# Products that nobody reads in TensorE's idle stretches of a three-stage mixer and feed-forward kernel

### What does this kernel compute?

```python
mod = silu(c) @ w_mod                       # sa, ca, ga, sb, cb, gb: rows of 512
h = layernorm(x) * (1 + ca) + sa
zxbcdt = h @ in_proj_w.T                    # 2048 x 2320
xBC = silu(conv4(xBC)); dt = softplus(dt + dt_bias)
y = chunked state-space scan (16 heads of 64, state 128)
y = rmsnorm(y * silu(z)) * norm_w
x = x + ga * (y @ out_proj_w.T)
h = layernorm(x) * (1 + cb) + sb
h = silu(h @ w_gate) * (h @ w_up)           # 2048 x 2048
h = keep the 2 largest of every 4 (h)
x = x + gb * (h @ w_down)
```

### What does the change do?

A helper issues products of a 128x128 float32 tile of ones with itself into a PSUM bank whose contents are not read before they are overwritten. It is called in nine places of TensorE's stream in straight code, ahead of waits, and once after each of three of the first four turned tiles. Nothing waits for these products by a semaphore of their own, and nothing else is changed. The rest of the diff passes `ones` to the last stage and moves the wait for the constants ahead of the first of these products.

```diff
+def keep_running(pe, bank, ones, n):
+
+    for _ in range(n):
+        pe.matmul(bank[:, 0:P], ones[:, :], ones[:, :], start=True, stop=True)
+
@@ project_stage, TensorE
+                pe.wait_ge(sem("const_made"), 5)
+                keep_running(pe, acc_bank[3], ones, 28)
                 pe.wait_ge(sem("c_wide"), 1)
                 mod_row(0)
                 mod_row(1)
-                pe.wait_ge(sem("const_made"), 5)
                 turn_row(0, 0)
                 turn_row(1, 1)
                 for i in range(TT):
                     turn(0, i)
+                    keep_running(pe, acc_bank[3], ones, (0, 12, 4, 20)[i])
                 block_body(0, True, 0, first=True)
                 with pe.Fori(1, NB - 1) as b:
                     block_body(b, True, b % 2)
                 block_body(NB - 1, False, (NB - 1) % 2)
+                keep_running(pe, mod_bank, ones, 20)
@@ scan_stage, TensorE
+                keep_running(pe, y_pair[:, 1, :], ones, 16)
                 segments(0, 0, range(4))
+                keep_running(pe, y_pair[:, 1, :], ones, 6)
                 cb(0, 0)
                 turn_x(0, 0, True)
                 turn_b(0, 0)
+                keep_running(pe, y_pair[:, 1, :], ones, 8)
                 over_chunks(pe, body)
+                keep_running(pe, seg_bank[0], ones, 10)
                 turn_x1(NCH - 2, 0)
+                keep_running(pe, seg_bank[0], ones, 14)
                 pe.wait_ge(sem("off_scaled"), NCH)
                 project_out(NCH - 1, 1, False)
+                keep_running(pe, seg_bank[0], ones, 40)
                 pe.wait_ge(sem("g_made"), NCH - 1)
                 turn_x1(NCH - 1, 1)
@@ ffn_stage, TensorE
                 pe.sem_inc(sem("down_ready"), DOWN0)
+                keep_running(pe, down_bank[3], ones, 20)
                 gate_up(0, 0, 0)
```

More of the change, by code:

```diff
@@ L152, in build @@
                        modcol, dt, mx, gT_h, gT_l, raw, w_gu)
-        ffn_stage(nc, sem, sb, ps, w_gu, w_down, x1_dram, gT_dram, out, modrow, gT_h, gT_l, raw)
+        ffn_stage(nc, sem, sb, ps, w_gu, w_down, x1_dram, gT_dram, out, modrow, gT_h, gT_l, raw, ones)
 def tile_statistics(dve, sem, tag, blk, x_tiles, stats, mv, idle):
@@ L1336, in _, with ffn_stage @@
                 turn_b(0, 0)
+                keep_running(pe, y_pair[:, 1, :], ones, 8)
                 over_chunks(pe, body)
+                keep_running(pe, seg_bank[0], ones, 10)
                 turn_x1(NCH - 2, 0)
+                keep_running(pe, seg_bank[0], ones, 14)
                 pe.wait_ge(sem("off_scaled"), NCH)
                 project_out(NCH - 1, 1, False)
+                keep_running(pe, seg_bank[0], ones, 40)
                 pe.wait_ge(sem("g_made"), NCH - 1)
                 turn_x1(NCH - 1, 1)
-def ffn_stage(nc, sem, sb0, ps, w_gu, w_down, x1_dram, gT_dram, out, modrow, gT_h, gT_l, raw):
+def ffn_stage(nc, sem, sb0, ps, w_gu, w_down, x1_dram, gT_dram, out, modrow, gT_h, gT_l, raw, ones):
     with ExitStack() as st:
```

### What did one profiled run look like?

How to read it: one execution, slowest core, us unless ns; L and a number is a source line. 1 busy time by engine, 2 the same in 40 slices (tenths; PEclk the granted TensorE clock), 3 DMA queues, 4 the chain that set the end, 5 groups by cost and what they waited for, 6 DMA issues and landing times. The chain is left out here.

```text
span 1091.3 us, 14917 instructions
## 1 busy us (share of the span) xinstructions
PE 1032.4 (95%) x4881; PEld 814.2 (75%) x4881; DVE 735.0 (67%) x1137; ACT 436.7 (40%) x803; POOL 127.8 (12%) x179
## 2 busy tenths in 40 slices
PE   5999999999699999999768999999999999999998
PEld 2767788887476776677557888888888888888886
DVE  3782948586478777877545757476784758757466
ACT  3442434355466667666343322333231322322221
POOL 1100040000233443342200000000000000000000
PEclk9899999999799999999979999999999999999999
DMA  5763254314334434433850203011251500202001
GB/s 169 238 191 99 59 155 137 113 30 135 140 107 164 140 125 144 163 126 107 277 214 20 78 0 116 0 58 57 77 192 77 175 17 22 93 0 96 0 1 78
DMA packets 74495, 114.26 MB, mean 105 GB/s; under 512 B 5088, under 2 KB 46048, under 8 KB 74464
## 3 DMA queue, kind: packets, MB, share of 16 engines
q1 hardware_dynamic: 65632, 87.66, 24.6%
q0 software_dynamic: 8832, 26.22, 7.2%
HBM read 78.20 MB, written 35.65 MB: 104 GB/s over the span
## 5 line engine op out<-in xcount | busy, mean ns | idle before, releaser
L79 PE MATMUL ps<-gT_h,gu_h 128*128 128x512 f32 x512 | 201.0, 393 | 10.3 <-DVE gu_l L1482 6.8
L80 PE MATMUL ps<-gT_l,gu_h 128*128 128x512 f32 x512 | 200.5, 392 | 0.0
L81 PE MATMUL ps<-gT_h,gu_l 128*128 128x512 f32 x512 | 200.4, 391 | 0.0
L1550 DVE TENSOR_TENSOR hid<-sg,ps 128x512 f32<-128x512 f32 x64 | 43.8, 686 | 144.1 <-PE ps L81 95.9
L79 PE MATMUL ps<-hT_h,win_h 128*128 128x512 f32 (+1 forms) x304 | 124.2, 409 | 3.4 <-DVE hT_l L211 2.9
L80 PE MATMUL ps<-hT_l,win_h 128*128 128x512 f32 (+1 forms) x304 | 121.5, 400 | 0.0
L79 PEld LDWEIGHTS ps<-gT_h,gu_h 128*128 128x128 f32 x512 | 97.0, 190 | 31.4 <-issue 7.1
L81 PE MATMUL ps<-hT_h,win_l 128*128 128x512 f32 (+1 forms) x304 | 120.3, 396 | 0.0
L81 PEld LDWEIGHTS ps<-gT_h,gu_l 128*128 128x128 f32 x512 | 96.9, 189 | 20.3
L80 PEld LDWEIGHTS ps<-gT_l,gu_h 128*128 128x128 f32 x512 | 97.1, 190 | 20.1
L1468 ACT ACTIVATE hs_h<-hid 128x512 fp32r<-128x512 f32 x64 | 39.6, 630 | 169.1 <-DVE hid L1527 92.9
(11 more groups left out here) (188 smaller groups left out, 1750.6 us busy)
## 6 DMA issues: line engine op xcount, KB each, us to landing
xz_scratch<-stage SPq DMA_DIRECT2D x72, 256.0 KB, 2.3
ffn_raw<-w_gu SPq DMA_DIRECT2D x32, 512.0 KB, 3.2
xz<-xz_scratch SPq DMA_DIRECT2D x16, 640.0 KB, 4.4
xz<-xz_scratch SPq DMA_DIRECT2D x16, 512.0 KB, 3.6
ffn_raw<-w_down SPq DMA_DIRECT2D x16, 512.0 KB, 4.2
win_raw<-w_in SPq DMA_DIRECT2D x8, 580.0 KB, 5.1
xblk<-x POOLq DMA_DIRECT2D x4, 1024.0 KB, 7.5
wm<-w_mod POOLq DMA_DIRECT2D x4, 1024.0 KB, 6.2
```

The costliest lines, as they stand in the source:

```text
L79: pe.matmul(out, lh, rh, start=(start and i == 0), stop=False)
L80: pe.matmul(out, lh, rl, start=False, stop=False)
L81: last = pe.matmul(out, ll, rh, start=False, stop=(stop and i == n - 1))
L1550: dve.tensor_tensor(hid[:, j, :], sg[:, j % 2, :], up_bank[j % 2], ALU.mult)\
```

### How long did it take before?

| | before |
|---|---|
| median of 3 runs | 1093.41 us (1093.28 to 1095.24) |
| the profiled execution, its own time | 1092.92 us |
| span of the profile | 1091.3 us |
| TensorE (PE) busy | 1032.4 us, 95% |
| VectorE (DVE) busy | 735.0 us, 67% |
| ScalarE (ACT) busy | 436.7 us, 40% |

### Did it help?

Run time went up by 0.74%.

The changed kernel took 1101.14 us (median of 5 runs, 1101.12 to 1105.55), the kernel before 1094.19 us beside it (1093.28 to 1097.49). The ratio is 1.0074, with a 95% interval of 1.005 to 1.0097: slower by some 7 us.

The account below looks back on a forecast made before the run. TensorE waits on other engines, then starts at half clock; added products cost whatever outlasts their gaps. Head 0, first seam +1.5, second seam +4 gave about +5 us: 1098 us, range 1089 to 1102.

Parts of the forecast that it names:

- the head: 28 products at the start, 20 ahead of the projection: turns about 1 us later, projection regains some 2.5 us; sum about 0.
- the first seam: 20 products around the barrier, 30 more after: next stage 0.7 us late, full clock returns about 4.5 us; sum +1.5.
- the second seam: 40 products ahead of the scan's last turn and 20 behind the barrier, with small clock gains: sum +4 us.
- Price of one product: One added product, a 128-column quarter of a 512-column float32 product: about 0.21 to 0.25 us at full clock, twice at half.
- The 40 products: Ahead of the scan's last turn: 9.2 us against a 4.16 us gap, +5 us, less 0.5 for turning fast.
- The 10 and 14 products: Second seam, ahead of the 40: the projection ahead of the last turn was to gain 0.3 us.
- The 20 products of the feed-forward stage: Behind the second seam's barrier: 4.6 us where some 2.6 are free, giving back about 1.8 us of slow products.
- The way to the other side: Products of ones cost 0.11 us, fillers fit all gaps, clock gives back some 7 us: 1086 us; any speedup had 0.17.

### Why was the prediction right in its direction and too small in one term?

**The main cause.** The change is slower by 0.74% (ratio 1.005 to 1.0097, 1101.14 us against 1094.19) because the added products outlast the gaps that they were put into. Two places hold most of it: 40 products, 9.1 us long, in a gap of 4.2 us ahead of the last turn of the scan, and 20 products at the start of the feed-forward stage, 7.1 us long where some 2.6 us were free. Without the 40 alone the kernel took 1097.78 us, without the 20 alone 1098.79 us, without both 1096.34 us, a ratio of 1.0012 (0.9994 to 1.0029) to the kernel before. With half as many products at every place it took 1089.7 us, 0.9963 (0.9946 to 0.9981) of it: the idea has a gain, and the counts lost it.

The forecast was 1098 us against 1093.41, so +4.6 us, as a sum of three places: 0 at the head, +1.5 at the first seam, +4 at the second. Its own terms come to more: those of the second seam (+5, -0.5, -0.3, and 4.6 less 2.6 less 1.8) add up to 4.4, and all of them to 5.9 us.

**Price of one product: held.** The prediction took 0.21 to 0.25 us at full clock, from the float32 products of 512 columns in the trace before. The 40 took 9.09 us, so 0.23 us each. The Trainium skill, FP8 and Floating Point Precision, section TensorE Precision Notes, has true float32 make four passes through the array; the traces agree in size, as a float32 product of 512 columns takes two starts 0.43 us apart, 0.86 us, and a float32r one of the same shape starts every 0.23 us, a ratio of 3.7.

**The head: its sum held, its way did not.** The prediction had turns about 1 us later and a late start of the projection cancel against some 2.5 us of regained clock, sum 0. The 28 products ended at 10.8 us, but the modulation rows then ran in 7.03 us instead of 10.03 and the turns came only 0.2 to 0.3 us late (23.01 us instead of 22.68). The projection began 1.05 us late (29.24 against 28.19 us) and regained 2.6 us, so that its 51st product was 1.55 us early (41.34 against 42.89). Most of that gain went into a wait for ScalarE's `xraw`, which grew from 0.55 to 1.55 us at 52 us; the last product of the stage started at 272.20 us against 272.11. In four other executions, with the same instructions up to there, it started at 271.67 to 273.31 us: the first 28 products took 8.1 to 9.4 us, as their rate doubled at 5.9 us in the one and at 8.7 us in the other. So the head came out between 0.4 us early and 1.2 us late, and a sum of 0 was in part luck.

**The first seam: held.** It was put at +1.5 us up to a product of the first chunk at 288.96 us, for 20 products around the barrier and 30 behind it. That product came at 290.45 us, 1.5 us late, of which the head had 0.1; as it ran at full clock (1.98 us instead of 2.42), 1.0 us was left at the turning of the next chunk. The scan stage itself started 1.2 us late (277.32 against 276.08 us) and not 0.7. A kernel with only the head's and the first seam's products took 1095.4 us in the median of its faster runs, against 1093.1 us in those of the kernel before, so 2.3 us; its trace has 1.2 us from the head and 1.0 from this seam.

**The 40 products: held.** They were put at +5 us less 0.5 us for the faster turn. In the trace the stage was 4.1 us late ahead of the second seam and 8.6 us late at the last turn, so this cost 4.5 us; 0.5 us came back as the turn ran at full clock (0.60 us instead of 1.09 us). The 10 and 14 products ahead of it were put at -0.3 us and came to -0.1: the stage was 4.1 us late at 532.72 us, ahead of them, and 4.0 us at 547.05 us, at the last product of the output projection.

**The 20 products of the feed-forward stage: here the step failed.** The prediction priced them at full clock, 4.6 us against 2.6 us free behind the barrier, and set 1.8 us of regained clock against the excess, +0.2 us in all. TensorE idled 4.36 us at the barrier just ahead of them, and the granted clock was 0.50 in the stretch that followed:

```profile
561.20:564.00 2.80, 2.80 (x13) 2.80 (x14) 1.92 (x2) 2.75 (x3) 0.92 (x2) 0.50 0.28 105
```

So they took 7.10 us, and the first real product came 7.0 us into the stage instead of 2.6: +4.5 us, less 1.9 us regained, +2.6 us. Taking them away gave 2.4 us back. The 40 products ahead of the barrier did not keep the clock up across it, and the 20 behind it paid for the slow clock themselves, with work that is worth nothing. This term, +0.2 us forecast and +2.6 us in the trace, is the difference between the 4.6 us forecast and the 7.0 us between the medians. The first seam and the 40 came out some 0.5 us each below their terms, which about makes up for the 1.3 us that the forecast's rounding had dropped.

**The way to the other side did not occur.** It needed a product of ones at 0.11 us. But it named the right condition: with half as many products the total in each gap is what that price would have given, and that kernel was faster by 0.37%, some 4 us where this way had 7.

**The clock at new places is not the cause.** In the profiled execution the clock also fell at 296 us and at 525 us, which cost 1.6 and 1.5 us and which the trace before does not have. With the second seam's products alone, and nothing added before 530 us, both drops were there; with the 40 and the 20 away, in an execution of 1094.87 us, neither was. They come and go between executions, behind waits of 3.0 and 2.1 us that all these kernels have. They fit the two groups, some 4 us apart, into which the runs fall, of the kernel before as well: 13 of 19 runs from 1091.8 to 1094.1 us with a mean granted clock of 0.978 to 0.981, and 6 from 1097.2 to 1097.9 with 0.975. Where in those six the clock was lower is not shown, as no such execution of the kernel before was traced. The Trainium skill, TensorE: Matmul & The Clock Gate, Part 1: The HAM clock gate, says that the monitor's window runs freely and that one kernel can therefore show different amounts of slow work from run to run. What these traces show agrees: the same 3 us at 296 us had a granted clock of 0.59 in one execution and of 1.00 in another.

**The sum.** 12.0 us between the two profiled spans are, but for rounding, 0.1 for the head, 1.0 for the first seam, 1.6 and 1.5 for the two drops, 4.0 for the 40 products (4.5 less 0.5), 4.5 less 1.9 for the 20, and 1.3 for a longer half-clock stretch behind a wait of 3.54 us, which both kernels have. It ends at 593.81 us in the kernel before and at 604.48 us in the changed one; 3 us from some 3 us behind it, in this order:

```profile
597.00:600.00 3.00, 3.00 (x14) 2.46 (x13) 0.00 (x0) 1.63 (x3) 0.00 (x0) 0.99 0.00 0
...
608.00:611.00 3.00, 3.00 (x9) 2.33 (x8) 0.00 (x0) 1.00 (x2) 0.00 (x0) 0.57 0.00 0
```

Without the two drops and this stretch 7.6 us are left, near the 7.0 us between the medians. Three of the five runs of the changed kernel took 1101.1 us with a mean granted clock of 0.995, and the profiled one 1104.87 us with 0.990. That the stretch at 604 us was shorter in those three is likely by these means, and not shown.

### What carries over to other kernels?

Products that only keep TensorE's clock up must end before the real operands are ready: count the gap from the row's idle time, divide by the measured duration of the very product used at the clock that will hold there, and stay below it, since an engine that works in order turned the excess into delay here (4.5 us for the 40). Do not put them behind a barrier or any wait long enough for the clock to have fallen already; there let the real work run through the slow clock, which was 2.4 us cheaper here than 20 products ahead of it. And judge such a change by the start of the first real instruction behind each gap, not by busy shares, which rise either way.

### What was not expected of the hardware?

- 4.36 us of idling at the barrier brought the clock to half although TensorE had been busy without a break for the 31 us before (525.29 to 556.81 us); the next 20 small float32 products needed 7.10 us, and the 10 in the kernel with half the counts 4.6 us.
- The same place had a granted clock of 0.59 in one execution and of 1.00 in others (296 to 299 us, behind 3.0 us of idling), and the place at 525 us, behind 2.1 us, 0.54 and 1.00. Each moves the total by some 1.5 us, so a difference of 2 us in this kernel needs many runs of both sides.
- The same 28 products at the start of the kernel took 8.10 to 9.41 us in five profiled executions. Their records started 0.21 us apart at first and 0.11 us apart later, and the change came between 5.9 and 8.7 us.
